# Group 0 turned on TensorE, group 1 normalised on GpSimd, and another order of the entry work in a five-layer gated graph network

## The chip, the cores and the metric

The kernel runs on one core of a Trainium2 chip. The metric is device time in microseconds; the median of several runs is compared. The engines are called PE (TensorE), DVE (VectorE), ACT (ScalarE), POOL (GpSimd) and SP (SyncE, which here only issues DMAs).

## What is computed

64 graphs of 128 nodes with 128 features go through a layer norm, a ReLU and five rounds of a gated recurrent unit; the result, masked, is added to x.

```python
h = maximum(layernorm(x), 0)
A = (adj != 0)
for l in range(5):
    m = h @ weight[l]
    agg = einsum('bij,bid->bjd', A, m)
    gi = agg @ w_ih.T + b_ih
    gh = h @ w_hh.T + b_hh
    r = sigmoid(i_r + h_r); z = sigmoid(i_z + h_z)
    n = tanh(i_n + r * h_n)
    h = (1 - z) * n + z * h
out = x + h * mask
```

## The kernel before

Four graphs make a group, so 16 groups, and a group's layer is an item: 80 items, whose order `item_order` lays out so that two layers of one group are at least four items apart. Groups 0 to 4 enter as items 0 to 4, item 5 is group 0's second layer, item 6 is group 5's first. A tile of a group is 128x512 (features by 4 x 128 nodes, "turned", or nodes by features, "natural").

All products run in f16 with each operand split into a high and a low half (`..._hl`), three matmuls for a product. The weights are multiplied by a power of two first (`scale`, undone by `unscale` in the activations). The scale comes from a bound on the weights' norms: three sums of squares (ACT), a matmul with ones (PE), then a bound on DVE (`weight_bound`, L811 to L816), its power -1/2 on POOL (L1005), and three DVE operations that round it to a power of two (`weight_scale`, L822 to L827). `whh_hl` (L594, L839) and `v_hl` (L571, L805) wait for it. `v` is W_ih times a layer's weight, made on PE at the start (L414) and copied out of PSUM by ACT (`v_copy`, L563).

The entry of a group g: load of x and adj (SP queue); `statistics` (DVE, four bn_stats and four bn_aggr, L680, L686); `root_of_variance` (POOL, L952, L957, and for groups that ACT normalises L961, L965); the normalising into PSUM bank ps_x, on DVE for groups 0, 5, ... (`normalise`, L694) or on ACT for groups 1 to 4 (`act_normalise`, L496); `nat_high` (ACT, ReLU to the f16 high half, L505); `nat_low` (DVE, L700); the transpose of both halves by one DMA on the SP queue (`turn_h0`, L270) into `hT_hl[g]`, which PE's from_h needs; and `h0` (POOL, L970), the f32 sum of both halves. `edge_matrix` (DVE, L674) makes the 0/1 matrix in f16.

An item k on PE is `from_h(k)` (nine matmuls of 512 columns into ps_z, ps_r, ps_hn), then `aggregate(k+1)` (eight of 128 columns, L366, L367), then `from_agg(k)` (nine of 512 columns). A product is lines L372 to L374. Beside it ACT runs `agg_high` (L509), `sigmoid_r`, `sigmoid_z`, `tanh` and `h_high`, DVE `agg_low`, `rhn`, `pre_n` and `zdiff`, POOL `difference` (L978), `update` (L984) and `h_low` (L991). After `h_low(k)` a DMA transposes the new state back (`turn_h`, L280) for the aggregate of the group's next layer.

Every engine executes its instructions in the order they are written. For the first eight items that order is written out by hand, call by call, on ACT, DVE and POOL, and for the first loads and transposes on SP; from step 8 (`RAMP`) on loops give it. PE runs 20 transposes of an identity as a warm-up, and `keep_clock(6)` and `keep_clock(10)` before and after `aggregate(0)`, which write nothing that is read.

## Time and profile before

| | |
|---|---|
| median of 3 runs | 372.62 us (372.42 to 373.43) |
| profiled execution | 373.32 us, its span 371.5 us |
| PE busy | 362.4 us (98%) |
| POOL, DVE, ACT busy | 314.3, 301.7, 286.3 us |
| HBM | 45 GB/s over the span |

All times of rows are microseconds from the start of the span. A row of a timeline gives the start, the time in us (of several instructions merged, up to the last one's end), the engine, the line and the operation. Matmuls are pipelined: a 512-column one is 0.38 us long, but the next can start well before it ends, so the distance of two starts is what counts. What is not counted in the span lies before and after it.

### The profile page before, as it was taken

The page shows a single profiled execution, that of the slowest core. Times are in us where ns is not written, and L with a number is a line of the kernel's source. Part 1 is how long each engine was busy: PE and PEld are TensorE (multiplying, and loading weights), DVE is VectorE, ACT ScalarE, POOL GpSimd, SP SyncE. Part 2 cuts the span into 40 slices and gives each one's busy share as a digit, 9 for nine tenths or more (in the row PEclk, how much of TensorE's full clock was granted, in tenths as well). Part 3 has the DMA queues.
Part 4 walks back from the last instruction along what each step waited for, and adds up shares of the span by engine and source line. Part 5 has one row for each costly group of instructions (what it writes and reads, how often), then busy time and mean ns, then how long its engine had stood idle before and what let it go on. Part 6 is the DMA issues. An engine that isn't in the chain of part 4 may idle for free.

```text
span 371.5 us, 6544 instructions
## 1 busy us (share of the span) xinstructions
PE 362.4 (98%) x2158; PEld 187.3 (50%) x2158; DVE 301.7 (81%) x593; ACT 286.3 (77%) x442; POOL 314.3 (85%) x291
## 2 busy tenths in 40 slices
PE   7899999999999999999999999999999999999995
PEld 6544445455555545555554555555555555555553
DVE  4999888888778998989879797798775767668785
ACT  3998786888878778787887777778777777877773
POOL 3689999999899898899898898898798687877674
PEclk9999999999999999999999999999999999999999
DMA  8776835586665373764725936538083347734163
GB/s 233 156 173 142 144 60 78 98 171 106 126 62 103 76 128 63 140 117 106 140 40 117 131 66 104 68 44 155 8 132 62 60 84 100 127 59 84 31 85 114
DMA packets 163777, 37.99 MB, mean 102 GB/s; under 512 B 144928, under 2 KB 163616, under 8 KB 163744
## 3 DMA queue, kind: packets, MB, share of 16 engines
q1 hardware_dynamic: 162640, 36.79, 55.1%
q10 hardware_dynamic: 1104, 0.79, 0.7%
q8 instruction: 17, 0.28, 0.3%
q14 instruction: 16, 0.13, 0.2%
HBM read 12.40 MB, written 4.19 MB: 45 GB/s over the span
## 4 chain that ended last, share of the span: by engine, by line
PE 70%; POOL 11%; DVE 10%; issue 4%; DMA 3%; ACT 2%; DVEq 0%; SPq 0%; ACTq 0%; POOLq 0%
PE ps_r L374 7%; PE ps_r L372 7%; PE ps_r L373 7%; PE ps_z L374 7%; PE ps_z L372 7%; PE ps_z L373 7%; PE ps_hn L372 4%; PE ps_agg L366 4%; PE ps_agg L367 4%; PE ps_hn L374 4%; PE ps_hn L373 4%; PE ps_in L374 3%; PE ps_in L373 3%; PE ps_in L372 3%; POOL d L978 3%
## 5 line engine op out<-in xcount | busy, mean ns | idle before, releaser
L984 POOL TENSOR_TENSOR hT<-n,d 128x512 f32<-128x512 f32 x78 | 99.5, 1275 | 35.2 <-DVE d L726 35.1
L978 POOL TENSOR_TENSOR d<-hT,n 128x512 f32<-128x512 f32 x78 | 101.0, 1295 | 0.0
L706 DVE TENSOR_TENSOR agg_hl<-ps_agg,agg_hl 128x512 f16<-128x512 f32 x80 | 54.8, 685 | 41.1 <-ACT agg_hl L509 40.4
L533 ACT ACTIVATE n<-t,bih,unscale 128x512 f32<-128x512 f32 x78 | 63.4, 812 | 31.0 <-DVE t L720 29.6
L991 POOL TENSOR_TENSOR hT_hl<-hT,hT_hl 128x512 f16<-128x512 f32 x64 | 74.1, 1158 | 3.7 <-ACT hT_hl L559 3.4
L516 ACT ACTIVATE r<-ps_r,bsum,unscale 128x512 f32<-128x512 f32 x80 | 62.3, 779 | 5.4 <-PE ps_r L374 1.1
L714 DVE SCALAR_TENSOR_TENSOR t<-ps_hn,bhn,r 128x512 f32<-128x512 f32 x80 | 59.7, 746 | 6.5 <-ACT r L516 5.5
L523 ACT ACTIVATE ps_z<-ps_z,bsum,unscale 128x512 f32<-128x512 f32 x78 | 58.4, 749 | 6.7 <-PE ps_z L374 6.2
L509 ACT CAST agg_hl<-ps_agg 128x512 f16<-128x512 f32 x80 | 46.6, 583 | 21.8 <-PE ps_agg L367 21.5
L720 DVE TENSOR_TENSOR t<-ps_in,t 128x512 f32<-128x512 f32 x79 | 54.6, 691 | 7.8
L726 DVE TENSOR_TENSOR d<-ps_z,d 128x512 f32<-128x512 f32 x78 | 53.1, 681 | 2.7 <-POOL d L978 2.6
L559 ACT CAST hT_hl<-hT 128x512 f16<-128x512 f32 x64 | 39.0, 610 | 7.8 <-POOL hT L984 7.7
L366 PE MATMUL ps_agg<-edges,nat 128*128 128x128 f16 x320 | 44.3, 219 | 0.3 <-DMA nat<-hT_hl 0.2
L367 PE MATMUL ps_agg<-edges,nat 128*128 128x128 f16 x320 | 44.3, 219 | 0.0
L366 PEld LDWEIGHTS ps_agg<-edges,nat 128*128 128x128 f16 x320 | 31.3, 98 | 10.6 <-issue 1.0
L367 PEld LDWEIGHTS ps_agg<-edges,nat 128*128 128x128 f16 x320 | 31.3, 98 | 9.0
L372 PE MATMUL ps_z<-hT_hl,whh_hl 128*128 128x512 f16 x80 | 30.3, 379 | 1.8 <-DMA hT_hl<-nat 1.8
L372 PE MATMUL ps_hn<-hT_hl,whh_hl 128*128 128x512 f16 x80 | 30.4, 380 | 0.6 <-DVE t L714 0.5
L372 PE MATMUL ps_r<-hT_hl,whh_hl 128*128 128x512 f16 x80 | 30.3, 379 | 0.0
L373 PE MATMUL ps_z<-hT_hl,whh_hl 128*128 128x512 f16 x80 | 30.3, 379 | 0.0
L374 PE MATMUL ps_z<-hT_hl,whh_hl 128*128 128x512 f16 x80 | 30.3, 379 | 0.0
L373 PE MATMUL ps_r<-hT_hl,whh_hl 128*128 128x512 f16 x80 | 30.3, 379 | 0.0
(132 smaller groups left out, 708.4 us busy)
## 6 DMA issues: line engine op xcount, KB each, us to landing
x_in<-in_x SPq DMA_DIRECT2D x16, 256.0 KB, 3.2
adj_in<-in_adj SPq DMA_DIRECT2D x16, 256.0 KB, 3.8
x_block<-in_x SPq DMA_DIRECT2D x48, 64.0 KB, 2.4
out<-x_block SPq DMA_DIRECT2D x48, 64.0 KB, 2.0
nat<-hT_hl SPq DMA_TRANSPOSE x64, 3.3
out<-x_in SPq DMA_DIRECT2D x2, 256.0 KB, 2.3
wt<-in_weight_t ACTq DMA_DIRECT2D x1, 320.0 KB, 5.3
hT_hl<-nat SPq DMA_TRANSPOSE x16, 3.3
```

The lines of the kernel that those rows point to most:

```text
L366: nc.tensor.matmul(graph(ps_agg, b), src[:, b, :], graph(edges[g], b), start=True, stop=False)
L367: last = nc.tensor.matmul(graph(ps_agg, b), src[:, GRAPHS + b, :], graph(edges[g], b), start=False, stop=True)
L372: nc.tensor.matmul(ps[:, :], w_hi, hl[:, HI, :], start=start, stop=False)
L373: nc.tensor.matmul(ps[:, :], w_lo, hl[:, HI, :], start=False, stop=False)
L374: return nc.tensor.matmul(ps[:, :], w_hi, hl[:, LO, :], start=False, stop=stop)
L516: nc.scalar.activation(r_sb[k % 2][:, :], ps_r[:, :], ACT.Sigmoid, bias=bsum[:, 0:1], scale=unscale[:, 0:1]).then_inc(r_ready, 1)
L523: nc.scalar.activation(to[:, :], z[:, :], ACT.Sigmoid, bias=bsum[:, 1:2], scale=unscale[:, 0:1]).then_inc(z_ready, 1)
L533: nc.scalar.activation(n[:, :], t_sb[k % 2][:, :], ACT.Tanh, bias=bih[:, 2:3], scale=unscale[:, 0:1]).then_inc(n_ready, 1)
L714: nc.vector.scalar_tensor_tensor(out=t_sb[k % 2][:, :], in0=ps_hn[:, :], scalar=bhn[:, 0:1], in1=r_sb[k % 2][:, :], op0=ALU.add, op1=ALU.m ...
L978: nc.gpsimd.tensor_tensor(d_sb[k % 2][:, :], hT[g][:, :], n_sb[k % 2][:, :], ALU.subtract).then_inc(diff_ready, 1)
L984: nc.gpsimd.tensor_tensor(hT[g][:, :], n_sb[k % 2][:, :], d_sb[k % 2][:, :], ALU.add).then_inc(h_ready, 1)
L991: nc.gpsimd.tensor_tensor(hT_hl[g][:, LO, :], hT[g][:, :], hT_hl[g][:, HI, :], ALU.subtract).then_inc(h_lo_ready, 1)
```

## The change

Group 0 is no longer transposed by DMA: PE multiplies its natural halves with an f16 identity (`turn_first_high` into ps_agg, `turn_first_low` into ps_x), ACT copies the two banks into `hT_hl[0]` (`first_high`, `first_low`), and from_h(0) and h0(0) wait for these. Group 1 is normalised on POOL into an SBUF tile `normed`, from which nat_high(1) and nat_low(1) read; minus_mean and shift of group 1 are not made. The scale is made by two DVE operations on the bits of the bound (a shift and a mask, then a subtraction), with no clamp and no power on POOL. from_h(0) computes ps_hn first and ps_z last. `keep_clock(10)` goes. The first 13 transfers of SP are loads in another order, and transposes of h0 follow; adj(6) is loaded before the transpose of group 2, x(6) after. The hand-written orders of ACT, DVE and POOL are rearranged; what follows from step 8 on is as before. The diff, without declarations of semaphores and without the later part of the three rearranged orders:

```diff
         left, z_left = sb("left", [P, COLS]), ring("z_left", 2, [P, COLS])
         x_block = ring("x_block", X_RING, [P, GRAPHS, P // BLOCK, BLOCK])
 
-        ACT_NORMS = (1, 2, 3, 4)
-        DVE_NORMS = [g for g in range(G) if g not in ACT_NORMS]
+        POOL_NORM, ACT_NORMS = 1, (2, 3, 4)
+        DVE_NORMS = [g for g in range(G) if g != POOL_NORM and g not in ACT_NORMS]
...
-        edges = ring("edges", G, [P, COLS], F16)
+        edges, ident16 = ring("edges", G, [P, COLS], F16), sb("ident16", [P, P], F16)
...
         def wait_normed(eng, g):
-            if g in ACT_NORMS:
+            if g == POOL_NORM:
+                eng.wait_ge(pool_normed, 1)
+            elif g in ACT_NORMS:
                 eng.wait_ge(act_normed, ACT_NORMS.index(g) + 1)
             else:
                 eng.wait_ge(normed_ready, DVE_NORMS.index(g) + 1)
...
+        holders = [("norm", g) for g in range(FIRST_GROUPS) if g != POOL_NORM]
+
+        def normed_in(g):
+            return flat(normed) if g == POOL_NORM else ps_x[:, :]
+
         for step in range(ITEMS + 3):
             holders += [("out", k) for k in LEAVING if k + 2 == step and k < LAST - 2]
...
             kind, which = holders[i - 1]
-            if kind == "norm":
+            if i == 1:
+                eng.wait_ge(turned_lo_ready, 1)
+            elif kind == "norm":
                 eng.wait_ge(nat0_hi_ready, which + 1)
                 eng.wait_ge(nat0_lo_ready, which + 1)
             else:
                 wait_left(eng, which)
+
+
+        def h0T_count(g):
+            return (g // NAT0_RING + (g % NAT0_RING != 0)) * DMA
...
             load_x(0)
             load_x(1)
             sp.dma_start(whh[:, :], w_hh_t).then_inc(whh_loaded, DMA)
+            load_x(2)
+            load_adj(2)
+            load_x(3)
+            load_x(5)
             load_adj(0)
-            load_x(2)
-            load_x(3)
             load_adj(1)
-            turn_h0(0)
             load_x(4)
-            load_adj(2)
+            load_adj(4)
             load_adj(3)
+            load_adj(5)
             turn_h0(1)
-            load_adj(4)
-            load(5)
+            load_adj(6)
             turn_h0(2)
+            load_x(6)
             turn_h0(3)
-            load_x(6)
             turn_h0(4)
-            load_adj(6)
             for _, _, do, which in sorted(plan, key=lambda p: p[:2]):
                 do(which)
                 if do is load and which == 7:
...
                     src = nat[i % NAT_RING]
                 if k >= 1:
                     pe.wait_ge(agg_lo_ready, k)
+                else:
+                    pe.wait_ge(turned_hi_ready, 1)
...
                 g, l = ORDER[k]
                 hl, z = hT_hl[g], ps_z[k % Z_RING]
                 if l == 0:
-                    pe.wait_ge(h0T_loaded[g % NAT0_RING], (g // NAT0_RING + 1) * DMA)
+                    if g > 0:
+                        pe.wait_ge(h0T_loaded[g % NAT0_RING], h0T_count(g))
                     if k == 0:
+                        pe.wait_ge(turned_lo_ready, 1)
                         pe.wait_ge(whh_lo_ready, 1)
-                        pe.wait_ge(v_raw_ready, len(LATE_V))
                     if k == 1:
                         pe.wait_ge(v_lo_ready, 2)
                 else:
                     pe.wait_ge(h_lo_ready, KEPT_UP_TO[AT[g, l - 1]])
                 if k >= Z_RING:
                     pe.wait_ge(zdiff_ready, k - Z_RING + 1)
+                if k == 0:
+
+                    product(ps_hn, whh_hl, 2, hl, True, True).then_inc(hn_done, 1)
+                    pe.wait_ge(v_raw_ready, 2)
+                    product(ps_r, whh_hl, 0, hl, True, False)
+                    pe.wait_ge(v_raw_ready, 3)
+                    product(z, whh_hl, 1, hl, True, False)
+                    return
                 product(z, whh_hl, 1, hl, True, False)
-                if k >= 1:
-                    pe.wait_ge(r_ready, k)
+                pe.wait_ge(r_ready, k)
                 product(ps_r, whh_hl, 0, hl, True, False)
-                if k >= 1:
-                    pe.wait_ge(rhn_ready, k)
+                pe.wait_ge(rhn_ready, k)
                 product(ps_hn, whh_hl, 2, hl, True, True).then_inc(hn_done, 1)
 
             def from_agg(k):
...
                                                 start=False, stop=b == 2 * i + 1)
                     last.then_inc(last_out, 1)
 
+            def turn_first(out, i):
+                for b in range(GRAPHS):
+                    last = nc.tensor.matmul(graph(out, b), nat0[0][:, i * GRAPHS + b, :], ident16[:, :], start=True, stop=True)
+                return last
+
+            def turn_first_high():
+                pe.wait_ge(ident_ready, 2)
+                pe.wait_ge(nat0_hi_ready, 1)
+                turn_first(ps_agg, HI).then_inc(turned_hi, 1)
+
+            def turn_first_low():
+                pe.wait_ge(nat0_lo_ready, 1)
+                turn_first(ps_x, LO).then_inc(turned_lo, 1)
+
             def keep_clock(n):
 
...
+            turn_first_high()
             keep_clock(6)
+            turn_first_low()
             aggregate(0)
-            keep_clock(10)
             for step in range(ITEMS):
                 if step - 3 in PE_EXITS:
                     output(step - 3)
...
                     act.wait_ge(agg_done, FIRST_AT[g - NAT0_RING] + 1)
-                    act.wait_ge(h0T_loaded[g % NAT0_RING], (g // NAT0_RING) * DMA)
-                nc.scalar.activation(part(nat0[g % NAT0_RING], HI), ps_x[:, :], ACT.Relu).then_inc(nat0_hi_ready, 1)
+                    if g > NAT0_RING:
+                        act.wait_ge(h0T_loaded[g % NAT0_RING], h0T_count(g - NAT0_RING))
+                nc.scalar.activation(part(nat0[g % NAT0_RING], HI), normed_in(g), ACT.Relu).then_inc(nat0_hi_ready, 1)
+
+            def first_high():
+                act.wait_ge(turned_hi, 1)
+                nc.scalar.copy(hT_hl[0][:, HI, :], ps_agg[:, :]).then_inc(turned_hi_ready, 1)
+
+            def first_low():
+                act.wait_ge(turned_lo, 1)
+                nc.scalar.copy(hT_hl[0][:, LO, :], ps_x[:, :]).then_inc(turned_lo_ready, 1)
...
@@ -586,64 +638,64 @@
             square(1, flat(wt), 2 * W3, L * P)
             act.wait_ge(whh_loaded, DMA)
             square(2, whh[:, :], W3, W3)
+            v_copy(2)
+            whh_high()
             nat_high(0)
-            v_copy(2)
+            v_high(0)
+            v_high(1)
+            first_high()
             v_copy(3)
-            act_normalise(1)
-            act.wait_ge(scale_ready, 1)
-            nc.scalar.activation(whh_hl[:, HI, :], whh[:, :], ACT.Copy, scale=scale[:, 0:1]).then_inc(whh_hi_ready, 1)
             nat_high(1)
+            first_low()
+            agg_high(0)
             v_copy(4)
-            v_high(0)
-            agg_high(0)
             act_normalise(2)
-            v_high(1)
+            agg_high(1)
             nat_high(2)
-            agg_high(1)
             sigmoid_r(0)
             act_normalise(3)
             nat_high(3)
-            v_high(2)
             tanh(0)
             sigmoid_r(1)
+            sigmoid_z(0)
             agg_high(2)
             act_normalise(4)
-            sigmoid_z(0)
             nat_high(4)
-            agg_high(3)
             sigmoid_r(2)
             tanh(1)
+            agg_high(3)
+            h_high(0)
...
-                nc.vector.scalar_tensor_tensor(out=part(nat0[g % NAT0_RING], LO), in0=ps_x[:, :], scalar=0.0,
+                nc.vector.scalar_tensor_tensor(out=part(nat0[g % NAT0_RING], LO), in0=normed_in(g), scalar=0.0,
                                                in1=part(nat0[g % NAT0_RING], HI), op0=ALU.max,
                                                op1=ALU.subtract).then_inc(nat0_lo_ready, 1)
...
 
-            def weight_bound():
+            def weight_scale():
+
 
                 dve.wait_ge(squares_done, 1)
                 nc.vector.tensor_copy(squares[:, :], ps_hn[:, 0:GATES]).then_inc(bound_ready, 1)
                 dve.wait_ge(bound_ready, 1)
-                nc.vector.scalar_tensor_tensor(out=bound[:, :], in0=squares[:, 0:1], scalar=squares[:, 1:2],
+                nc.vector.scalar_tensor_tensor(out=bound, in0=squares[:, 0:1], scalar=squares[:, 1:2],
                                                in1=squares[:, 2:3], op0=ALU.mult, op1=ALU.max).then_inc(bound_ready, 1)
                 dve.wait_ge(bound_ready, 2)
-                nc.vector.tensor_scalar(bound[:, :], bound[:, :], 2.0 ** -80, 2.0 ** 120, ALU.max,
-                                        ALU.min).then_inc(bound_ready, 1)
-
-            def weight_scale():
-
-                dve.wait_ge(root_ready, 1)
-                nc.vector.tensor_scalar(root[:, :], root[:, :], 2.0 ** 14, None, ALU.mult).then_inc(root_ready, 1)
-                dve.wait_ge(root_ready, 2)
-                nc.vector.scalar_tensor_tensor(out=rough[:, :], in0=root[:, :], scalar=2.0 ** 23 + 1, in1=root[:, :],
-                                               op0=ALU.mult, op1=ALU.subtract).then_inc(rough_ready, 1)
-                dve.wait_ge(rough_ready, 1)
-                nc.vector.scalar_tensor_tensor(out=scale[:, :], in0=root[:, :], scalar=2.0 ** 23 + 1, in1=rough[:, :],
-                                               op0=ALU.mult, op1=ALU.subtract).then_inc(scale_ready, 1)
+                nc.vector.tensor_scalar(half.bitcast(I32), bound.bitcast(I32), 1, 0xFF << 23,
+                                        ALU.logical_shift_right, ALU.bitwise_and).then_inc(half_ready, 1)
+                dve.wait_ge(half_ready, 1)
+                nc.vector.tensor_scalar(scale[:, :].bitcast(I32), half.bitcast(I32), -1.0, float((14 + 127 + 63) << 23),
+                                        ALU.mult, ALU.add).then_inc(scale_ready, 1)
 
             def weight_unscale():
                 dve.wait_ge(scale_ready, 1)
...
@@ -843,64 +890,63 @@
             statistics(0)
             statistics(1)
             normalise(0)
-            weight_bound()
-            edge_matrix(0)
-            nat_low(0)
             weight_scale()
             statistics(2)
-            weight_unscale()
+            statistics(3)
+            nat_low(0)
+            edge_matrix(0)
+            whh_low()
             edge_matrix(1)
-            whh_low()
             nat_low(1)
-            statistics(3)
             agg_low(0)
             v_low(0)
-            edge_matrix(2)
+            statistics(4)
+            weight_unscale()
             v_low(1)
             nat_low(2)
-            statistics(4)
+            edge_matrix(2)
             rhn(0)
             agg_low(1)
             pre_n(0)
             nat_low(3)
+            edge_matrix(3)
             statistics(5)
             rhn(1)
             agg_low(2)
-            edge_matrix(3)
+            pre_n(1)
             edge_matrix(4)
-            pre_n(1)
             zdiff(0)
             nat_low(4)
-            agg_low(3)
             rhn(2)
             pre_n(2)
+            agg_low(3)
             normalise(5)
             zdiff(1)
...
+            def pool_normalise(g):
+                i = g % STAT_RING
+                pool.wait_ge(rstd_ready, g + 1)
+                for b in range(GRAPHS):
+                    last = nc.gpsimd.tensor_scalar(normed[:, b, :], x_in[g][:, b, :], moment[i][:, b, 0:1],
+                                                   rstd[i][:, b:b + 1], ALU.subtract, ALU.mult)
+                last.then_inc(pool_normed, 1)
+
             def h0(g):
-                pool.wait_ge(h0T_loaded[g % NAT0_RING], (g // NAT0_RING + 1) * DMA)
+                if g == 0:
+                    pool.wait_ge(turned_hi_ready, 1)
+                    pool.wait_ge(turned_lo_ready, 1)
+                else:
+                    pool.wait_ge(h0T_loaded[g % NAT0_RING], h0T_count(g))
                 nc.gpsimd.tensor_tensor(hT[g][:, :], hT_hl[g][:, HI, :], hT_hl[g][:, LO, :],
                                         ALU.add).then_inc(h0_ready, 1)
 
...
                                     pattern=[[-1, P]], channel_multiplier=1).then_inc(ident_ready, 1)
+            pool.wait_ge(ident_ready, 1)
+            nc.gpsimd.tensor_copy(ident16[:, :], ident[:, :]).then_inc(ident_ready, 1)
             nc.gpsimd.memset(minus_half[:, :], -0.5).then_inc(zeroed, 1)
             nc.gpsimd.memset(zeros[:, :], 0.0).then_inc(zeroed, 1)
             pool.wait_ge(zeroed, 4)
             root_of_variance(0)
             root_of_variance(1)
-            pool.wait_ge(bound_ready, 3)
-            nc.gpsimd.tensor_tensor(root[:, :], bound[:, :], minus_half[:, 0:1], ALU.pow).then_inc(root_ready, 1)
+            pool_normalise(POOL_NORM)
             root_of_variance(2)
             root_of_variance(3)
             h0(0)
+            root_of_variance(4)
             h0(1)
-            root_of_variance(4)
+            difference(0)
             h0(2)
-            difference(0)
             root_of_variance(5)
             h0(3)
             update(0)
             difference(1)
             h_low(0)
+            h0(4)
```

## Rows read from the trace of the kernel before

**Rows 1.** The page: busy time of each engine, share, instructions.
```profile
PE 362.4 (98%) x2158; PEld 187.3 (50%) x2158; DVE 301.7 (81%) x593; ACT 286.3 (77%) x442; POOL 314.3 (85%) x291
```

**Rows 2.** Timeline of PE: start, us, engine, line, operation, tiles.
```profile
1.54 4.53 PE L463 MATMUL ps_r<-ident 128*128 128x128 f32 x20 [1.54 <-POOL ident L997]
...
11.41 1.26 PE L459 MATMUL ps_hn<-ident 128*128 128x128 f32 x10
13.98 0.38 PE L372 MATMUL ps_z<-hT_hl,whh_hl 128*128 128x512 f16 x1 [1.31 <-DMA hT_hl<-nat]
14.20 0.38 PE L373 MATMUL ps_z<-hT_hl,whh_hl 128*128 128x512 f16 x1
...
16.18 0.22 PE L366 MATMUL ps_agg<-edges,nat 128*128 128x128 f16 x1
...
19.27 0.39 PE L372 MATMUL ps_z<-hT_hl,whh_hl 128*128 128x512 f16 x1 [0.46 <-DMA hT_hl<-nat]
...
23.61 0.38 PE L372 MATMUL ps_z<-hT_hl,whh_hl 128*128 128x512 f16 x1
...
28.03 0.38 PE L372 MATMUL ps_z<-hT_hl,whh_hl 128*128 128x512 f16 x1
...
32.37 0.38 PE L372 MATMUL ps_z<-hT_hl,whh_hl 128*128 128x512 f16 x1
...
34.66 0.23 PE L366 MATMUL ps_agg<-edges,nat 128*128 128x128 f16 x1 [0.19 <-DMA nat<-hT_hl]
```

**Rows 3.** List of waits, PE, whole span: total us, times, longest us.
```profile
PE ps_z L372 <- DMA hT_hl<-nat: 1.8, 2, 1.3
```

**Rows 4.** DMA issues, adj(1) and transposes 0 and 1: us to landing last.
```profile
adj_in<-in_adj SPq DMA_DIRECT2D x1, 256.0 KB, 6.5
...
hT_hl<-nat SPq DMA_TRANSPOSE x1, 3.2
...
hT_hl<-nat SPq DMA_TRANSPOSE x1, 4.9
```

**Rows 5.** Timeline of DVE, 9 to 14 us.
```profile
9.60 0.15 DVE L816 TENSOR_SCALAR bound<-bound 128x1 f32<-128x1 f32 x1
9.67 0.45 DVE L674 TENSOR_SCALAR edges<-adj_in 128x512 f16<-128x512 f32 x1
10.05 0.67 DVE L700 SCALAR_TENSOR_TENSOR nat<-ps_x,nat 128x512 f16<-128x512 f32 x1
...
11.01 0.16 DVE L827 SCALAR_TENSOR_TENSOR scale<-root,rough 128x1 f32<-128x1 f32 x1
11.08 0.87 DVE L680 BATCH_NORM_STATS2 stats<-x_in 128x6 f32<-128x128 f32 x4
...
12.28 0.13 DVE L832 RECIPROCAL unscale<-scale 128x1 f32<-128x1 f32 x1
...
13.03 0.64 DVE L839 SCALAR_TENSOR_TENSOR whh_hl<-whh,scale,whh_hl 128x384 f16<-128x384 f32 x1
13.59 0.68 DVE L700 SCALAR_TENSOR_TENSOR nat<-ps_x,nat 128x512 f16<-128x512 f32 x1
```

**Rows 6.** Timeline of the SP queue: start and us of an issue.
```profile
4.34 1.12 SPq L262 DMA_DIRECT2D adj_in<-in_adj  x1
...
14.29 1.28 SPq L270 DMA_TRANSPOSE hT_hl<-nat  x1
```

**Rows 7.** Windows, 7 to 8 us: length, PE clock, DMA share, GB/s.
```profile
7.00:8.00 1.00, 1.00 1.19 287
```

**Rows 8.** Timeline of ACT, the copy of an aggregate out of PSUM.
```profile
14.21 0.57 ACT L509 CAST agg_hl<-ps_agg 128x512 f16<-128x512 f32 x1
```

**Rows 9.** Timeline of POOL.
```profile
1.19 0.29 POOL L997 TENSOR_SCALAR_AFFINE_SELECT ident<-ident 128x128 f32<-128x128 f32 x1 [0.24 <-POOL ident L995]
...
23.98 1.28 POOL L978 TENSOR_TENSOR d<-hT,n 128x512 f32<-128x512 f32 x1
```

**Rows 10.** All edge matrices: ns min, median, max; first, last start.
```profile
L674 DVE TENSOR_SCALAR edges<-adj_in x16: 414/1034/1387, 9.7 to 253.3; 128x512 f16<-128x512 f32 x16
```

82 lines of the change are left out of this document (44 added, 38 removed).

## The prediction

> **What bounds the kernel now.** I read the engines' totals first: PE is busy 362.4 of 371.5 us, the next engine 314 [rows 1]. A PE that is busy is not yet a PE at its peak, so I then read PE's own timeline for the pitch of its work [rows 2]. One item is 18 matmuls of 512 columns and 8 of 128. The first two stand 0.22 us apart (13.98, 14.20), and from one from_h to the next are 4.34 us (28.03 to 32.37) in which nothing waits: 9 x 0.216 = 1.94 us for from_h, as much for from_agg, the remaining 0.45 for aggregate. Eighty items of 4.33 us are 346 us. PE's work is the bound, and no part of the change removes a matmul from an item. What it can move is when the first item starts and the holes in PE's stream behind that. Read off the same timeline, they are:
> - agg(1) at 16.18 where 13.98 + 1.94 = 15.92 was possible: 0.26
> - from_h(1) at 19.27 where 16.18 + 0.45 + 1.94 = 18.57 was possible: 0.70. The list of waits names the DMA transpose that turns group 1 [rows 3].
> - from_h(2) at 23.61 is 4.34 behind: no hole. from_h(4) at 32.37 is 8.76 behind that, for two items of 4.33: 0.10
> - agg(5) at 34.66 where 32.37 + 1.94 = 34.31 was possible: 0.35; it waits for the transpose of group 0's first new state, so for POOL.
>
> That is 1.41 us to be had up to 34.66, 0.38% of the run. The tail behind item 78 is untouched, and the order from step 8 on is the same code.
>
> **Part 1: the start of from_h(0), 13.98 now.** It waits for the DMA transpose of group 0, 3.2 us from issue to landing [rows 4]. The change takes that wait away but puts two others there: turned_lo_ready and whh_lo_ready, both at the end of a longer DVE queue. I walk DVE with the durations of its timeline [rows 5]; a successor starts about 0.07 before its predecessor's record ends (9.67 behind 9.60 + 0.15).
> - normalise, the copy and the bound stand as before, so `half` starts where the third small operation starts now, 9.60. `scale` is one operation of 0.15 later: ready at 9.93. Before it was 11.01 + 0.16 = 11.17, with POOL's power and two more DVE operations between. Gain of the scale alone: 1.24 us.
> - but statistics(2) and (3) now come next, 12.28 - 11.08 = 1.20 each: 9.85 to 12.25. x(3) stands in the same place of the load queue as before and is there.
> - nat_low(0), 0.67: 12.25 to 12.92. edge_matrix(0) starts 12.85 and takes 10.05 - 9.67 = 0.38; whh_low 13.23 to 13.87 (0.64).
> - adj(0) is now the eighth load of the SP queue. The seventh is issued at 4.34 [rows 6] and lands 6.5 later [rows 4], 10.84; in steady flow 256 KB at 287 GB/s take 0.91 [rows 7], so adj(0) lands at 11.75, ahead of 12.85. Hidden, with 1.1 us to spare.
> - PE turns the low half from 12.95: four f16 matmuls, never shown for this use; the nearest are aggregate's, 0.22 each at 0.45 / 8 = 0.056 pitch [rows 2], so about 0.5 with the weight load. The upper bound is the whole duration four times, 0.9. ScalarE's copy out of PSUM is the same shape as agg_high, 0.57 [rows 8]: 13.47 to 14.04.
>
> So from_h(0) starts at about 14.1: the turning is shorter than the transposing DMA, and the two statistics ahead of nat_low(0) eat it. ScalarE itself is free by then (it has eight instructions of 0.35 to 0.6 behind the scale, to about 13.3).
>
> **Part 2: group 1 on POOL.** ScalarE loses the four normalising instructions of group 1, and POOL loses a power and two tiny operations and gains four tensor_scalar of 128x128. No row shows that form. The nearest is affine_select on 128x128, 0.29; a quarter of a 128x512 tensor_tensor gives 0.32 [rows 9]. Taken: 0.3 each, 9.4 to 10.6, with ends of 0 and of one whole 1.28 each (to 14.5, which would delay nat_high(1) from 12.8 and everything behind by 1.5). I take 0.3 since the shape is the affine's. It is hidden by ScalarE's queue, which reaches nat_high(1) at about 12.8. The f16 identity lies before POOL's first variance and costs nothing.
>
> It costs something elsewhere. Edge matrices, DVE tensor_scalar from SBUF to SBUF, take 0.41 at least but 1.03 in the median and 1.39 at most [rows 10], the one at 9.67 being short: they stretch where POOL runs tensor work. `half` and `scale` (9.60 to 9.93) are such operations, now beside POOL's new work: 0 to 0.3 each, I take 0.15 in all. That puts from_h(0) at 14.25, 0.27 later than before.
>
> The Trainium skill (SBUF — State Buffer, Who interferes with whom) says that DVE in a two-port mode and GpSimd hold a shared port pair for a whole instruction while the other blocks. By that rule the full 0.3 would fall on each of the two and from_h(0) would start at 14.7; the stretched edge matrices agree with the rule, and the small operations are not shown either way.
>
> **Part 3: from_h(1).** DVE continues: edge_matrix(1), nat_low(1) end at 15.0, 0.7 later than now (13.59 + 0.68 = 14.27 [rows 5]). The transpose of group 1 is therefore issued at 15.0, not 14.29 [rows 6]. It took 4.9 then, 3.2 for group 0 [rows 4]; what is ahead of it in the queue decides. Before, three loads issued after the transpose of group 0 stood ahead. Now all of them are issued early: the thirteenth load lands at 10.84 + 6 x 0.91 = 16.3. So I take the short end: 15.0 + 3.2 = 18.2, at worst 19.9. PE is there at 14.25 + 4.33 = 18.6 if agg(1) does not wait: agg_low(0), which now follows nat_low(1) at once, ends at 15.6, before PE needs it at 16.2, so the 0.26 goes. v_low(1), behind statistics(4) and the three operations of weight_unscale, ends at about 18.1: 0.5 of slack. from_h(1) starts at 18.6, not 19.27.
>
> **Part 4: up to agg(5).** Behind that nothing holds PE by my walk: rhn(0) ends at 19.7 and is needed at 19.9, the transpose of group 2 is issued at 18.8 and needed at 23.0. On POOL difference(0) stands before h0(2). Now it starts at 23.98 [rows 9], behind h0(2), which waits for the transpose of group 2; then it can start as soon as tanh(0) ends, at about 21.8. POOL is the long chain of this stretch, so h_low(0) comes 1.2 earlier (about 30.2), and its transpose lands at about 33.4, where PE needs it at 18.6 + 3 x 4.33 + 1.94 = 33.5. agg(5) moves from 34.66 to 33.5: 1.15 earlier. Several margins here are 0.2 to 0.3 us (agg_low(3), zdiff(1), the transposes of states 0 and 1), and one or two will be missed: I give 0.15 back.
>
> **Sum:** +0.27 (start) - 0.26 - 0.70 (part 3) - 0.10 - 0.35 (part 4) + 0.15 = -1.0 us. The profiled execution took 373.32 us, 1.8 outside its span of 371.5; the median of the three runs is 372.62. The 1.8 does not change, so I take the difference from the median: 371.6.
>
> **The rivals.**
> - B, the transpose of group 1 takes the place of the wait removed. If 13 loads drain more slowly than 0.91 each (the seventh's issue alone took 1.12 [rows 6]) the transposing begins late and lands 4.2 to 4.9 behind its issue: from_h(1) at 19.2 to 19.9. Then agg(5)'s hole still shrinks, net -0.4 to +0.2: 372.2 to 372.8. A fuller loss of the small margins ends in the same place. Chance 0.24.
> - C, all holes gone and no loss at the start: -1.41, 371.2, down to 370.9 if later margins widen too. For it: DVE's records may overlap more than I allow. Against it: two statistics stand ahead of nat_low(0). Chance 0.20.
> - D, slower: TensorE's clock. The granted clock reads 1.00 throughout, but the 20 transposes of the warm-up take 4.53 us and ten of the same kind later 1.26 [rows 2], 0.227 against 0.126 each: its levels of 1.2 and 2.4 GHz. The change drops those ten; between 10.5 and 14.2 PE still has some 2.2 us of work, but in four pieces instead of one block. If the clock falls before from_h(0) and stays low for as long as the warm-up took, 4.5 us hold 2.2 us of work: -1.0 + 2.2 = +1.2, 373.8. It decides only if the holes before from_h(0) grow beyond the one of 1.3 us that the clock survives now [rows 2, 3]; by my walk none does. Chance 0.06. The Trainium skill (TensorE: Matmul & The Clock Gate, What's actually happening) says that the throttled state is the default and activity releases it, which is this rival's mechanism; the trace shows the release, not a fall.
>
> **How the numbers follow.** Forecast -1.0, spread 371.1 to 372.1, chance 0.50. A measurement here can tell 0.3%, 1.12 us, from no change: below 371.50 is faster. Of the forecast's 0.50 some 0.22 lies below that; with C's 0.20 faster has 0.42. Slower is D, 0.06. The rest, 0.52, is within. The range 370.9 to 373.0 takes in C and B and the bound of the port waits, and leaves out D and the long end of POOL's normalising.
>
> **What would show it.** Right: `scale` ends near 10 us, from_h(0) starts at 14.0 to 14.5 behind ScalarE's copy of the turned low half, from_h(1) at 18.6, agg(5) at 33.5 with no DMA wait, and the pitch of 4.33 unchanged. Wrong: a wait of from_h(1) for the DMA transpose past 19 (B); POOL's four operations over 0.4 each; whh_low or ScalarE's copy ending past 14.8; the first matmuls of 512 columns 0.43 apart instead of 0.216 (D).

## The result, and the profile after

| | kernel before | changed kernel |
|---|---|---|
| median, 11 runs each on the same chip | 372.77 us (372.34 to 373.54) | 373.91 us (373.06 to 374.20) |
| ratio | | 1.0027, interval 1.0018 to 1.0035 |
| profiled execution, its span | 373.32, 371.5 us | 373.65, 371.9 us |

The change makes the kernel 1.1 us slower: not the 1.0 us faster of the forecast, and outside its range (373.0). In other rounds (a0_changed_again below) it was 0.8 us slower. The page of the changed kernel answers to [rows 1] and tells almost nothing:

```profile
PE 361.7 (97%) x2156; PEld 185.9 (50%) x2156; DVE 302.3 (81%) x591; ACT 285.8 (77%) x440; POOL 317.4 (85%) x293
...
L383 PE MATMUL ps_agg<-edges,nat 128*128 128x128 f16 x320 | 44.3, 219 | 1.3 <-DMA nat<-hT_hl 1.2
```

The second line is a group of part 5, and it is where the case turns: PE sat idle 1.3 us before one aggregate, for a DMA. PE's timeline of the changed kernel, the answer to [rows 2], shows which one. As before, distances of starts count:

```profile
11.20 0.83 PE L497 MATMUL ps_hn<-ident 128*128 128x128 f32 x6
12.70 0.40 PE L481 MATMUL ps_x<-ident,nat 128*128 128x128 f16 x4 [0.67 <-DVE nat L754]
...
13.77 0.39 PE L389 MATMUL ps_hn<-hT_hl,whh_hl 128*128 128x512 f16 x1
14.00 0.38 PE L390 MATMUL ps_hn<-hT_hl,whh_hl 128*128 128x512 f16 x1
...
18.40 0.38 PE L389 MATMUL ps_z<-hT_hl,whh_hl 128*128 128x512 f16 x1
...
33.80 0.23 PE L383 MATMUL ps_agg<-edges,nat 128*128 128x128 f16 x1
...
42.31 0.38 PE L391 MATMUL ps_hn<-hT_hl,whh_hl 128*128 128x512 f16 x1
43.93 0.23 PE L383 MATMUL ps_agg<-edges,nat 128*128 128x128 f16 x1 [1.25 <-DMA nat<-hT_hl]
```

Up to 34 us everything comes within 0.5 us of where the forecast put it: from_h(0) at 13.77 (14.25 forecast), from_h(1) at 18.40 (18.6), agg(5) at 33.80 (33.5). Then, behind the last product at 42.31, aggregate(7) could start at 42.31 + 0.22 = 42.53 and starts at 43.93: a hole of 1.40 us. It waits for the transpose of group 1's first new state. POOL makes the low half of that state (`h_low(1)`, the last row), SP issues the transpose (L295). L1028 is h0, L1036 difference, L1042 update, L1003 the power in `root_of_variance(6)`; the first row is `h_low(0)`:

```profile
29.43 1.16 POOL L1049 TENSOR_TENSOR hT_hl<-hT,hT_hl 128x512 f16<-128x512 f32 x1
30.55 1.15 POOL L1028 TENSOR_TENSOR hT<-hT_hl 128x512 f32<-128x512 f16 x1
...
32.89 2.51 POOL L1036 TENSOR_TENSOR d<-hT,n 128x512 f32<-128x512 f32 x2
35.46 1.26 POOL L1042 TENSOR_TENSOR hT<-n,d 128x512 f32<-128x512 f32 x1
...
37.09 1.02 POOL L1003 TENSOR_TENSOR rstd<-var_eps,minus_half 128x4 f32<-128x4 f32 x1
38.08 1.16 POOL L1049 TENSOR_TENSOR hT_hl<-hT,hT_hl 128x512 f16<-128x512 f32 x1
```

```profile
39.27 2.55 SPq L295 DMA_TRANSPOSE nat<-hT_hl  x1
```

In the kernel before, the same way from `h_low(0)` to the transpose is this (timelines of POOL and of the SP queue, kernel before):

```profile
30.30 1.15 POOL L991 TENSOR_TENSOR hT_hl<-hT,hT_hl 128x512 f16<-128x512 f32 x1
...
34.26 1.02 POOL L957 TENSOR_TENSOR rstd<-var_eps,minus_half 128x4 f32<-128x4 f32 x1
35.24 1.16 POOL L991 TENSOR_TENSOR hT_hl<-hT,hT_hl 128x512 f16<-128x512 f32 x1
```

```profile
37.44 1.34 SPq L280 DMA_TRANSPOSE nat<-hT_hl  x1
```

Two things differ. Before, three calls stand between `h_low(0)` and `h_low(1)`: difference(2), update(1) and `root_of_variance(6)`. The change puts h0(4), difference(3) and update(2) there as well, so `h_low(1)` starts 8.65 us behind `h_low(0)` and not 4.94, at 38.08 and not at 35.24, and the transpose is issued 1.83 us later. And it lands 4.6 us behind its issue where the one before took 3.6.

The entry itself, answers to [rows 5, 9] and to [rows 6]. DVE of the changed kernel:

```profile
9.36 0.15 DVE L871 TENSOR_SCALAR half<-bound 128x1 int32<-128x1 int32 x1
9.55 0.15 DVE L874 TENSOR_SCALAR scale<-half 128x1 int32<-128x1 int32 x1
...
12.89 0.61 DVE L886 SCALAR_TENSOR_TENSOR whh_hl<-whh,scale,whh_hl 128x384 f16<-128x384 f32 x1
...
16.83 0.89 DVE L882 TENSOR_TENSOR bsum<-bih,bhh 128x3 f32<-128x3 f32 x1
17.64 0.60 DVE L859 SCALAR_TENSOR_TENSOR v_hl<-ps_z,scale,v_hl 128x384 f16<-128x384 f32 x1
```

POOL, ACT and SP of the changed kernel:

```profile
9.26 3.15 POOL L1018 TENSOR_SCALAR normed<-x_in,moment,rstd 128x128 f32<-128x128 f32 x4
...
16.55 1.15 POOL L1028 TENSOR_TENSOR hT<-hT_hl 128x512 f32<-128x512 f16 x1
```

```profile
13.13 0.59 ACT L553 CAST hT_hl<-ps_x 128x512 f16<-128x512 f32 x1
```

```profile
14.47 1.54 SPq L285 DMA_TRANSPOSE hT_hl<-nat  x1
```

The scale is ready at 9.70, the turned low half at 13.72, and the transpose of group 1 lands 3.1 us behind its issue at 14.47, so at 17.6. POOL's normalising (L1018) takes 3.15 / 4 = 0.79 us an instruction, not 0.3.

### The profile page after: what moved, and what is told of

The parts are those of the page before. It is cut to its first block, busy times and chain, and to the rows that moved or that the text cites. A ratio compares the mean times of both kernels' runs of the same rounds, so it can differ in the third digit from the quotient of the medians.

```text
span 371.9 us, 6537 instructions
## 1 busy us (share of the span) xinstructions
PE 361.7 (97%) x2156; PEld 185.9 (50%) x2156; DVE 302.3 (81%) x591; ACT 285.8 (77%) x440; POOL 317.4 (85%) x293
## 4 chain that ended last, share of the span: by engine, by line
PE 73%; DVE 13%; ACT 4%; issue 4%; DMA 3%; POOL 1%; SPq 0%; DVEq 0%; ACTq 0%
PE ps_r L391 7%; PE ps_r L389 7%; PE ps_r L390 7%; PE ps_z L390 7%; PE ps_z L391 7%; PE ps_z L389 7%; PE ps_agg L383 4%; PE ps_agg L384 4%; PE ps_hn L389 4%; PE ps_hn L390 4%; PE ps_hn L391 4%; PE ps_in L390 4%; PE ps_in L391 4%; PE ps_in L389 4%; DVE t L768 3%
## 5 line engine op out<-in xcount | busy, mean ns | idle before, releaser
L1042 POOL TENSOR_TENSOR hT<-n,d 128x512 f32<-128x512 f32 x78 | 99.7, 1278 | 35.9 <-DVE d L780 35.6
L1036 POOL TENSOR_TENSOR d<-hT,n 128x512 f32<-128x512 f32 x78 | 101.4, 1301 | 1.5 <-ACT n L581 1.5
L389 PE MATMUL ps_hn<-hT_hl,whh_hl 128*128 128x512 f16 x80 | 30.4, 380 | 0.5 <-DVE t L768 0.3
L389 PE MATMUL ps_z<-hT_hl,whh_hl 128*128 128x512 f16 x80 | 30.3, 379 | 0.1
L390 PE MATMUL ps_hn<-hT_hl,whh_hl 128*128 128x512 f16 x80 | 30.3, 379 | 0.0
L391 PE MATMUL ps_hn<-hT_hl,whh_hl 128*128 128x512 f16 x80 | 30.3, 379 | 0.0
```

Source lines behind the costliest of these rows:

```text
L389: nc.tensor.matmul(ps[:, :], w_hi, hl[:, HI, :], start=start, stop=False)
L390: nc.tensor.matmul(ps[:, :], w_lo, hl[:, HI, :], start=False, stop=False)
L391: return nc.tensor.matmul(ps[:, :], w_hi, hl[:, LO, :], start=False, stop=stop)
L1036: nc.gpsimd.tensor_tensor(d_sb[k % 2][:, :], hT[g][:, :], n_sb[k % 2][:, :], ALU.subtract).then_inc(diff_ready, 1)
L1042: nc.gpsimd.tensor_tensor(hT[g][:, :], n_sb[k % 2][:, :], d_sb[k % 2][:, :], ALU.add).then_inc(h_ready, 1)
```

## The experiments

Each diff is against the changed kernel unless it says otherwise. Ratios are to the kernel before, run on the same chip in the same rounds.

### The changed kernel and the kernel before, once more

> The changed kernel once more, beside the other three on one chip. Theory H (group 1's new state is late): aggregate(7) again waits for the transpose of h_low(1), 0.1 us if that transpose lands 3.1 us behind its issue, 1.4 us if it lands 4.6 us behind it; agg(5) starts near 33.8. Median 373.9. Theory E (the new entry is itself slower in most executions than in the profiled one): from_h(1) starts well past 18.4 here.

Measured: 373.33 us (11 runs) beside 372.51 for the kernel before (29 runs), ratio 1.0022 (1.0014 to 1.0031). The hole before aggregate(7) is there again: PE and SP of this run,

```profile
43.76 0.23 PE L383 MATMUL ps_agg<-edges,nat 128*128 128x128 f16 x1 [1.28 <-DMA nat<-hT_hl]
```

```profile
39.06 1.23 SPq L295 DMA_TRANSPOSE nat<-hT_hl  x1
```

1.44 us behind a last product at 42.10, and a landing 4.7 us behind the issue.

> The kernel before once more, for a second profile. Theory T (the profiled execution of before was not a typical one): its span was 371.5 where spans of its executions are 370.2 to 371.3 with a median of 370.7; this profile has a span of 370.5 to 371.0 and smaller holes up to 48 us than the first (1.82 us in all from 13.98 on), by about 0.8 us. Theory S (the holes are the same in every execution): the same holes within 0.1 us.

Measured: 372.75 us (11 runs) beside 372.89, ratio 0.9992. What matters is its profile, since it took 372.48 us (span 370.6), while the profiled execution on which the prediction rests took 373.32 (span 371.5). PE of the kernel before, this second time, beside [rows 2]:

```profile
13.57 0.38 PE L372 MATMUL ps_z<-hT_hl,whh_hl 128*128 128x512 f16 x1 [1.21 <-DMA hT_hl<-nat]
...
18.02 0.38 PE L374 MATMUL ps_z<-agg_hl,v_hl 128*128 128x512 f16 x1
18.39 0.39 PE L372 MATMUL ps_z<-hT_hl,whh_hl 128*128 128x512 f16 x1
...
33.79 0.23 PE L366 MATMUL ps_agg<-edges,nat 128*128 128x128 f16 x1 [0.22 <-DMA nat<-hT_hl]
```

from_h(0) starts 0.41 us earlier than in [rows 2], from_h(1) 0.88, agg(5) 0.87. Right before from_h(1) the hole is 0.15 (18.39 - 18.02 - 0.22), where the first profile has 0.62 (the prediction's 0.70 holds 0.08 more, which lie before from_agg(0)). agg(5) stands at 33.79, which is where the changed kernel has it (33.80; 33.58 in a0). A third profile of the same code up to there, that of b1 below, agrees: 13.54, 18.49 and 33.81. So the first profile is the odd one of the three.

### Where does the hole before aggregate(7) come from: the order on POOL

e1_hlow1_before_update2:

```diff
             difference(3)
+            h_low(1)
             update(2)
             root_of_variance(6)
-            h_low(1)
```

> POOL does h_low(1) before update(2) and root_of_variance(6) instead of behind them, so that the transpose is issued about 2.4 us less two places of the queue earlier (the transpose of group 5 stands ahead of it: issue near 38.0, not 39.3). Theory H: the hole of 1.40 us before aggregate(7) goes, nothing else moves by more than 0.3; 1.0 to 1.4 us less than the changed kernel, so 372.5 to 372.9. Theory E: within 0.3 us of the changed kernel.

e2_hlow1_before_variance6:

```diff
             update(2)
-            root_of_variance(6)
             h_low(1)
+            root_of_variance(6)
```

> Only root_of_variance(6) moves behind h_low(1): h_low(1) is 1.27 us earlier and its transpose is issued at 38.0, the same place as with update(2) moved as well, since the transpose of group 5 (36.7 to 37.9) stands ahead in SP's queue. Theory H: the same gain as the larger move, 1.0 to 1.4 us. Theory E: none.

Measured: 372.53 us, ratio 1.0000 (0.9992 to 1.0009), and 372.61 us, ratio 1.0003 (0.9994 to 1.0011). The transposes are issued at 37.69 and 37.78 and land 3.3 and 3.2 us later. PE of e1 has no hole at aggregate(7):

```profile
42.14 0.38 PE L391 MATMUL ps_hn<-hT_hl,whh_hl 128*128 128x512 f16 x1
42.36 0.22 PE L383 MATMUL ps_agg<-edges,nat 128*128 128x128 f16 x1
```

Moving one call over one or two others gives 0.80 and 0.72 us against the changed kernel on the same chip (373.33), and with them the whole difference to the kernel before. The late `h_low(1)` is the loss. In e1 it starts at 35.06, in e2 at 36.50, and both transposes are issued within 0.1 us of each other, since that of group 5 (issued at 36.41 and 36.50) stands ahead of them in SP's queue: moving it over the 1.3 us of `root_of_variance(6)` is enough, though that call was ahead of it in the kernel before too. In e1, of the 1.40 us regained at 43 us 0.94 are left at 68 us (69.51 in a0, 68.57 here) and 0.80 in the median.

### Why does that transpose land late

First theory: the loads that SP issues right behind it share the DMA engines with it. e9_load8_behind_turn2 puts group 8's load behind the next transpose:

```diff
-            plan += [(max(FIRST_AT[g] - 14, 2.6), 2, load, g) for g in range(FIRST_GROUPS + 1, G)]
+            plan += [(max(FIRST_AT[g] - (13 if g == 8 else 14), 2.6), 2, load, g) for g in range(FIRST_GROUPS + 1, G)]
```

> The changed kernel with the three DMAs of group 8 (x, adj, block masks), which SP issues between the transposes of h_low(1) and h_low(2), moved behind the second. Theory J (the loads right behind it make the transpose of h_low(1) land 4.6 us behind its issue): it lands at 3.1 to 3.3, the hole before aggregate(7) shrinks from 1.4 to about 0.1, 0.8 to 1.2 us faster than the changed kernel. Theory I (something else, at about 40 us, lengthens it, such as the instruction fetch seen there): 4.5 to 4.7 stays, same time. In both the transpose of h_low(2), now with no load ahead, should land at about 3.2 instead of 4.8 to 5.0.

Measured: 373.67 us, ratio 1.0025 (1.0010 to 1.0039). The transpose of state 1 still lands 4.7 us behind its issue at 39.10, hole 1.48 us. That theory falls for this transpose. For the next one, of state 2, the loads now behind it had counted: with them ahead its issue takes 3.18 us and it lands 5.0 later (a0), without them 1.23 and 3.1.

Second theory: a fetch of instructions. The DMA view of the changed kernel from 40.0 to 40.5 us (queue: packets, MB, share of 16 engines) shows one:

```profile
q8 instruction: 1, 0.02, 16.8%
```

The one packet of 16 KB keeps one DMA engine for 0.168 x 16 x 0.5 = 1.3 us. The same view from 39 to 45 us, in 40 slices of 0.15 us, shows the fetch and the transpose together. The changed kernel (a0):

```profile
GB/s 5 0 0 0 0 109 0 0 101 200 205 195 131 26 7 9 10 9 10 114 297 329 264 273 191 82 14 27 263 106 297 294 270 300 294 283 290 297 135 43
```

The 109 in the sixth slice is the fetch (16 KB in 0.15 us, at 39.75). The transpose begins to move 0.5 us later at about 200 GB/s, falls at 41 us to 7 to 10 GB/s for five slices, no more than what one of 16 engines does (200 / 16 = 12), and only then goes on. It looks as if 15 engines wait for the one that began late; no view shows the engines one by one.

e5_more_pe_waits, e12_90_pe_waits and e11_130_pe_waits put 50, 90 and 130 waits that are already met into PE's queue, which leaves all work and its order as they are and was to move the fetches:

```diff
                 nc.tensor.transpose(graph(ps_r, i % GRAPHS), ident[:, :], ident[:, :])
+            for i in range(50):
+                pe.wait_ge(ident_ready, 1)
             pe.wait_ge(w_loaded, DMA)
```

> The changed kernel with 50 more waits on PE's queue, all satisfied, in the idle time behind the warm-up. They do no work, but each is an instruction that PE has to fetch, so every fetch of PE's instructions comes some 4 us earlier. Theory I (the transpose of h_low(1) lands 4.5 to 4.7 us behind its issue, not 3.1 to 3.3, because one DMA engine is held for 1.3 us at 40 us by an instruction fetch): the fetch moves to about 36, the transpose lands 3.1 to 3.4 behind its issue, the hole before aggregate(7) shrinks from 1.4 to 0.1 to 0.3; about 1 us faster than the changed kernel. Theory J (the long landing has another cause, such as the two loads behind it): the landing stays at 4.5 to 4.7 and the time at 373.3.

> The same with 90 waits. Theory F: the landing of the transpose of state 1 follows the distance to the nearest fetch: 4.5 or more with a fetch 0.7 to 1.2 us behind the issue, 3.0 to 3.3 with none within 2.5 us, and the hole before aggregate(7) with it (1.3 to 1.5, or at most 0.3). Theory O: 4.5 or more and 1.3 to 1.5 in either case.

> The changed kernel with 130 waits that are already met put on PE's queue between the warm-up and the first weight product. In the changed kernel the transpose of state 1, issued at 39.1 to 39.3 us, lands 4.6 to 4.7 behind its issue, and an instruction fetch of queue q8 begins at 39.75 to 40.0. Theory F (the fetch, which keeps one of the 16 DMA engines for about 1.2 us, is what lengthens it): if the padding moves that fetch out of 39.0 to 41.5, the transpose lands 3.0 to 3.3 behind its issue and the hole before aggregate(7) is at most 0.3 us. Theory O (something else in the order of that stretch): landing 4.5 or more and a hole of 1.3 to 1.5 wherever the fetch lies. If the fetch stays near 40, the run doesn't tell them apart. The median is 372.6 to 373.4 by F, as long as no other fetch meets a transpose that PE waits for.

And b1_before_with_late_hlow1 makes `h_low(1)` late in the kernel before:

```diff
             root_of_variance(6)
-            h_low(1)
             h0(4)
             update(2)
             difference(3)
+            h_low(1)
             difference(4)
```

> The kernel before with only h_low(1) moved on POOL, behind h0(4), update(2) and difference(3): its transpose is issued at about 39.5 instead of 36.5, some 3.2 us ahead of the time PE wants it (42.8), as in the changed kernel. Theory H: a hole before aggregate(7) of 0.1 (landing after 3.2) to 1.5 us (after 4.6) appears; 0.2 to 1.2 us slower than before. If the place of h_low(1) does not matter: the same time.

The transpose of state 1 in nine runs, with the start of the 16 KB fetch to a quarter of a microsecond:

| run | issued | nearest fetch | landing behind issue | hole before aggregate(7) |
|---|---|---|---|---|
| changed kernel | 39.27 | 40.00 | 4.6 | 1.40 |
| a0 | 39.06 | 39.75 | 4.7 | 1.44 |
| e3 (below) | 39.31 | 40.00 | 4.5 | 1.33 |
| e9 | 39.10 | 40.25 | 4.7 | 1.48 |
| e5, 50 waits | 39.22 | 39.50 | 3.8 | 0.54 |
| e12, 90 waits | 40.71 | 40.75 | 3.8 | 0.46 |
| e11, 130 waits | 42.55 | 42.50 | 3.7 | 0.51 |
| b1 | 39.16 | 43.75 | 3.1 | none |
| e1 | 37.69 | 40.00 | 3.3 | none |

Medians: e5 373.85 us (ratio 1.0028, 1.0012 to 1.0043), e12 374.26 (1.0042, 1.0030 to 1.0055), e11 376.17 (1.0098, 1.0083 to 1.0113), b1 373.21 (1.0020, 0.9998 to 1.0041). e11 pays for its padding at the start, and e12 1.16 us before from_h(1), whose transpose (issued 14.25, fetch at 16.5) landed 5.0 behind its issue. e5 has nothing of the kind: its profile (373.08 us, one of the shortest of runs that go from 372.81 to 375.97) has a hole smaller by 0.9 us and from_h(0) as early as a0's, but its median is no better than that of the changed kernel, where theory I expected about 1 us. Why isn't known. The rival, that something in the order of that stretch lengthens the landing whatever the fetch does, expected 4.5 or more in e11 and e12, and falls. In the nine rows, with the fetch 0.7 to 1.2 us behind the issue the landing is 4.5 to 4.7, with it at the issue or 0.3 behind 3.7 to 3.8 (there the issue itself takes 1.8 us instead of 1.23), with none near 3.1. But no run with this order kept the fetch away altogether: the fetches moved with the work.

The sixteen profiles hold some 90 transposes each, and together they say more than the nine rows. Counted were those that start behind 24 us and whose issue took at most 1.4 us, which leaves out those held up behind loads. 126 of them have a 16 KB fetch that begins 0.7 to 3.3 us behind the issue: 111 land 3.9 us or more behind it, the median is 4.7. With such a fetch between 1.5 us ahead of the issue and 0.7 behind it (24 transposes) the median is 3.25 and the longest 3.7. 946 have none in either stretch, and the longest of them is 3.9. 73 of these have a packet of 8 KB of another instruction queue (q14) 0.7 to 3.0 us behind the issue, median 3.5; the other 873 lie between 3.0 and 3.5. So the 3.6 of the kernel before, with such a packet 1.9 us behind the issue, fits as well. A fetch while the transpose is under way goes with nearly every long landing, and the larger fetch with the longer one. That is a strong case without being an experiment: no run takes the fetch away and leaves the rest, and 13 transposes with a fetch in reach landed in under 3.5 us.

In b1 `h_low(1)` is as late as in the changed kernel, no 16 KB fetch is near, the landing is 3.1 and aggregate(7) has no hole. Theory H had expected one of 0.1 to 1.5 us and a loss of 0.2 to 1.2; the ratio doesn't show one clear of noise. Its profile is not a typical execution: it took 375.19 us, 2 us above the median. It has holes that the kernel before doesn't have, one of 1.9 us at 53.66 for DVE and this one, for the next transpose (issued at 42.74 behind three loads, issue 3.34 us, landing 5.2, about what a0 has behind its loads):

```profile
47.94 0.23 PE L366 MATMUL ps_agg<-edges,nat 128*128 128x128 f16 x1 [0.80 <-DMA nat<-hT_hl]
```

The Trainium skill (Runtime: NRT & Kernel Launch, Instruction fetch mechanics) says that each sequencer fetches its next instructions in blocks of 16 KiB over a DMA queue of its own and that this is mostly hidden. The packets of q8 agree, 16 KB each; those of q14 have 8 KB. The page speaks of the engine that fetches. What the rows above add is a price for a transpose that shares the DMA engines with the fetch.

Without the long landing the late issue alone would have cost little: 39.27 + 3.1 to 3.3 is 42.37 to 42.57, and PE is ready at 42.53. Of the 1.40 us at most 0.1 belongs to the issue alone; the rest takes both, a landing of 4.6 and no margin left for it.

### The start: clock, group 0, scale, POOL

e3_keep_clock_back:

```diff
             aggregate(0)
+            keep_clock(10)
             for step in range(ITEMS):
```

> The ten idle transposes behind aggregate(0) are put back into the changed kernel. They take 1.26 us of PE from 13.6 on and PE has 0.25 us there. Theory clock (rival D): the level of the clock before from_h(0) matters, and time is given back, 1 us or more. Theory H: the matmul pitch is 0.216 us already in the changed kernel, the ten only delay from_h(0) from 13.77 to about 14.8; 0 to 1.0 us slower than the changed kernel, less than 1.0 because the wait before aggregate(7) absorbs it.

Measured: 373.82 us, ratio 1.0036 (1.0024 to 1.0048). In its timeline the ten transposes only stand in the way:

```profile
13.30 1.26 PE L497 MATMUL ps_hn<-ident 128*128 128x128 f32 x10
14.40 0.38 PE L389 MATMUL ps_hn<-hT_hl,whh_hl 128*128 128x512 f16 x1
14.61 0.38 PE L390 MATMUL ps_hn<-hT_hl,whh_hl 128*128 128x512 f16 x1
```

The products are 0.21 apart with and without them, and the granted clock reads 1.00 in both: it does not fall without them. On the same chip the changed kernel takes 373.33 (1.0022, up to 1.0031), so nothing is gained by the ten, and the medians are 0.5 us apart the other way.

e8_group0_by_dma turns group 0 by DMA again, all else as changed (its diff cut to the core):

```diff
             load_adj(5)
+            turn_h0(0)
             turn_h0(1)
...
-            turn_first_high()
             keep_clock(6)
-            turn_first_low()
             aggregate(0)
```

> One part undone: group 0 is turned by DMA again, issued behind the 13 loads and ahead of group 1's transpose; all else as changed. The transpose is issued at 12.7 at the earliest and finds loads ahead of it until 14 to 16: from_h(0) starts at 16 to 17 instead of 13.6. The transpose of group 1 comes behind it: 19 to 20. Theory H: PE starts 2.5 to 3 us later, of which the hole before aggregate(7) (1.4) takes up part, 1 to 2 us slower than the changed kernel. If the turning on PE were worth nothing, the same time.

Measured: 378.79 us, ratio 1.0155 (1.0134 to 1.0177). PE's timeline and the windows (length, PE busy, granted clock, DMA share, GB/s) of e8:

```profile
13.37 0.22 PE L381 MATMUL ps_agg<-edges,nat 128*128 128x128 f16 x1
17.54 0.61 PE L386 MATMUL ps_hn<-hT_hl,whh_hl 128*128 128x512 f16 x1 [3.95 <-DMA hT_hl<-nat]
17.94 0.63 PE L387 MATMUL ps_hn<-hT_hl,whh_hl 128*128 128x512 f16 x1
```

```profile
12.00:14.00 2.00, 0.61 (x8) 1.00 1.17 290
14.00:16.00 2.00, 0.00 (x0) 0.50 1.58 232
...
18.00:20.00 2.00, 2.00 (x6) 0.50 0.37 108
20.00:22.00 2.00, 2.00 (x15) 0.80 0.00 0
```

nat_low(0) stands behind two statistics on DVE, so the DMA is issued at 12.53 us (10.74 in the kernel before) and lands about 5.0 later, where [rows 4] have 3.2: from_h(0) comes 17.54 - 13.77 = 3.8 us later than in the changed kernel. In the hole of 3.95 us the granted clock is 0.50, the 1.2 GHz level, and the first products behind it stand 0.40 to 0.43 apart. Ahead of that hole PE had been idle for 1.98 us too, up to 12.99. Turning on TensorE is what makes the new order on DVE possible; the two belong together.

e4_scale_from_bits_alone is the kernel before with only the scale changed:

```diff
-            pool.wait_ge(bound_ready, 3)
-            nc.gpsimd.tensor_tensor(root[:, :], bound[:, :], minus_half[:, 0:1], ALU.pow).then_inc(root_ready, 1)
...
+                nc.vector.tensor_scalar(half.bitcast(I32), bound.bitcast(I32), 1, 0xFF << 23,
+                                        ALU.logical_shift_right, ALU.bitwise_and).then_inc(half_ready, 1)
```

> One part alone: the kernel before with the scale made from the bits of the bound, order kept. scale is ready about 1.2 us earlier (9.9, not 11.1), but whh_high stands behind act_normalise(1) in ACT's queue (12.4) and from_h(0) waits for the transpose of group 0; statistics(2) starts up to 0.6 earlier. Theory H: no gain of its own, 0 to 0.2 us. If the power on POOL were on the path: up to 1.2 us.

Measured: 373.03 us, ratio 1.0005 (0.9990 to 1.0020). Nothing, since from_h(0) waits for the DMA transpose there, at 13.86 us:

```profile
13.86 0.39 PE L373 MATMUL ps_z<-hT_hl,whh_hl 128*128 128x512 f16 x1 [1.45 <-DMA hT_hl<-nat]
```

e6_h0_behind_variance4 is e1 with one more call moved, so that POOL has only operations of four columns to do while DVE makes `bsum`:

```diff
             root_of_variance(3)
-            h0(0)
             root_of_variance(4)
+            h0(0)
             h0(1)
```

> The kernel with h_low(1) ahead of update(2), and h0(0) moved behind root_of_variance(4) as well. In its profile DVE's tensor_tensor of 128x3 in weight_unscale takes 0.89 us beside h0(0), not 0.15. Theory P (the two engines hold each other up over SBUF): the 128x3 operation takes 0.15 to 0.3, v_low(1) ends 0.6 earlier, from_h(1) starts 0.2 to 0.3 earlier and aggregate(5) up to 0.5 earlier; 0.3 to 0.5 us faster than without the move, 372.1. Theory Q (DVE was late for another reason): the 0.89 stays.

Measured: 372.27 us, ratio 0.9983 (0.9972 to 0.9993). e1 has 1.0000 (0.9992 to 1.0009), so the move is worth some 0.6 us by the ratios and 0.26 by the medians, which come from two chips. DVE of e6:

```profile
17.14 0.15 DVE L882 TENSOR_TENSOR bsum<-bih,bhh 128x3 f32<-128x3 f32 x1
```

In the changed kernel the same instruction takes 0.89 us at 16.83, ending at 17.72, just when POOL's h0(0) (16.55, 1.15 long) ends; in e6, where h0(0) starts at 19.11, it takes 0.15. The two holes of 0.28 and 0.21 us before from_h(1) and before its hn products, which the changed kernel and e1 have, are gone. The Trainium skill (SBUF — State Buffer, Who interferes with whom) says that a DVE instruction with two inputs in SBUF contends with a POOL instruction that reads SBUF. The traces agree: a price of 0.74 us on three columns.

### The version that beats both

e10_both_and_load8 is e6 with e9's load: both diffs above together.

> h_low(1) ahead of update(2), h0(0) behind root_of_variance(4), and the DMAs of group 8 behind the transpose of h_low(2). In the profile without the last move PE waits 0.19 us for the transpose of h_low(2); that goes. 0.1 to 0.3 us faster than 372.27, about 0.2% under the kernel before. If the loads behind a transpose do not matter, the same as without.

Measured: 371.92 us (371.73 to 372.21, 12 runs), ratio 0.9977 (0.9964 to 0.9990), 0.7 us better than the kernel before in the same rounds (372.62). Against e6 (0.9983) the load's place is not clear of noise. In its list of waits PE waits for nothing from 14 to 48 us, and the transpose of state 2 takes 1.23 us to issue and 3.1 to land. Aggregate(7) starts at 41.82.

## Why the prediction was wrong, step by step

**The sum against the median.** This step failed first. The prediction read 1.41 us of holes off one execution that took 373.32 us and subtracted them from the median of 372.62, with the sentence that what lies outside the span does not change. That is so, but the holes do change: in b0, at 372.48 us, they are 0.26 + 0.08 before agg(1)'s products, 0.15 before from_h(1), 0.07 and 0.37 up to agg(5), 0.93 together. Its from_h(0) starts at 13.57 (13.98 in [rows 2]). The prediction's absolute places for the changed kernel were good, to 0.5, 0.2 and 0.3 us; the gain was not, since the kernel before is usually at those places too. The forecast of -1.15 at agg(5) measured -0.86 against the profile it was read from (34.66 to 33.80), but 0.0 (changed kernel) and -0.21 (a0) against b0.

**Part 4, "one or two will be missed: I give 0.15 back".** This is the term with the wrong size: it measured 1.4. Of the margins it lists, agg_low(3), zdiff(1) and the transpose of state 0 held to within 0.16; the transpose of state 1 did not. The walk followed POOL up to h_low(0) and never wrote down that the new order puts h0(4), difference(3) and update(2) ahead of `h_low(1)` beside what stood there, 3.7 us more (8.65 - 4.94) on the engine that it called the long chain of the stretch. With its own end of h_low(0), 30.2, and these 8.65 us the issue would be at about 38.9. PE needs the transpose at 33.5 + 2 x 4.33 = 42.2, so with the landing of 3.2 to 4.9 of [rows 4] the estimate is a hole of 0 to 1.6 us: both landings were in its own rows, and the calls in the full orders. The prediction put a long landing down to the loads ahead in the queue. Ahead of this transpose there are none, and e9 rules out those behind it.

**Part 1, the start.** Right in mechanism, 0.5 us on the safe side. The scale was ready at 9.70 (9.93 forecast), the turning takes 0.40 us (0.5), the copy 0.59 (0.57), whh_low ends at 13.50 (13.87). `half` and `scale` took 0.15 each: no port wait, though POOL's normalising ran beside them. The 0.3 on each that the prediction gave as the full price is not there.

**Part 2, POOL.** 0.3 us an instruction was taken from the affine's shape; it is 0.79, within the bounds of 0 and 1.28. Its cover, ACT's queue before nat_high(1), held, but by 0.1 us only (the normalising ends at 12.41, nat_high(1) starts at 12.50). What the 2 us more did was push POOL's variances and h0(0) beside `bsum`, 0.49 us of small holes; e6, without them, is 0.3 to 0.6 us better than e1. The prediction looked for the port wait at the wrong instruction.

**Part 3, from_h(1).** Issue of the transpose forecast at 15.0, measured 14.47; landing forecast at 3.2, measured 3.1. Start at 18.40 and not 18.6. The wait for the DMA is gone, as forecast, and rival B is not what happened. What from_h(1) waits for is v_low(1): forecast to end at 18.1, it ended at 18.24, made late by bsum.

**The rivals.** B named the right kind of event, a transpose that lands 4.2 to 4.9 behind its issue, at the wrong transpose. D, the clock, had its price right in kind (e8 and e11 show it) and is not at work in the changed kernel. None of the rivals ended at +1.1 by the mechanism that did.

**Where the entry's small gain goes.** e1 has agg(7) at 42.36, b0 at 42.62, 0.26 earlier, and the medians are equal. At 68 us both wait for DVE, not for PE:

```profile
68.62 0.39 PE L372 MATMUL ps_hn<-hT_hl,whh_hl 128*128 128x512 f16 x1 [0.19 <-DVE t L714]
```

```profile
68.57 0.39 PE L389 MATMUL ps_hn<-hT_hl,whh_hl 128*128 128x512 f16 x1 [0.42 <-DVE t L768]
```

The first is b0, the second e1: PE's gain of 0.26 has become a longer wait, and 0.05 is left. Here a gain at PE's start is worth only what DVE's chain gains with it.
